# Three one-column scalar operations on VectorE written with two tensor operands instead of a per-partition scalar

**Profile.** The page is one execution under the profiler, slowest core; times in us unless marked ns, Lnnn a source line. Parts: engine busy times, 40 slices in busy tenths (PEclk is TensorE's granted clock), DMA queues, the critical chain, the costliest instruction groups (busy, mean ns, idle before and its releaser), DMA issues. The chain is left out here.

```text
span 228.9 us, 3052 instructions
## 1 busy us (share of the span) xinstructions
PE 125.9 (55%) x847; PEld 95.3 (42%) x860; DVE 191.0 (83%) x352; ACT 133.2 (58%) x199; POOL 124.8 (55%) x131
## 2 busy tenths in 40 slices
PE   0000010000403556692895998999899999667633
PEld 0000000000202236582783776877778686433321
DVE  0299999999999899899799999999999998755240
ACT  2339205943004413392574999898799898955721
POOL 0036397569276878088775794536219572505320
PEclk9999999999999997799799999999999999985555
DMA  4899910500000000000000000000000000000000
GB/s 113 348 399 387 356 49 2 181 0 0 0 0 0 0 0 1 0 4 0 1 0 0 3 0 3 23 4 1 23 3 23 0 27 0 27 0 24 0 23 23
DMA packets 7040, 11.73 MB, mean 51 GB/s; under 512 B 496, under 2 KB 5232, under 8 KB 7024
## 3 DMA queue, kind: packets, MB, share of 16 engines
q1 hardware_dynamic: 7024, 11.54, 14.0%
HBM read 10.49 MB, written 1.05 MB: 50 GB/s over the span
## 5 line engine op out<-in xcount | busy, mean ns | idle before, releaser
L681 PE MATMUL had_ps<-const_sb,hT 128*128 128x128 f32 x256 | 35.7, 285 | 0.0
L600 PE MATMUL up_ps<-wsum,ones 128*128 128x1 f32 x12 | 3.3, 348 | 56.2 <-ACT wg L448 24.8
L270 POOL TENSOR_TENSOR nd<-scan 128x512 f32<-128x512 f32 x16 | 23.5, 1471 | 19.5 <-DVE xk_pl L931 8.7
L681 PEld LDWEIGHTS had_ps<-const_sb,hT 128*128 128x128 f32 x256 | 32.7, 198 | 1.7 <-DVE hT L971 0.4
L326 POOL TENSOR_TENSOR hw_both<-h_sg,lnw_sb 128x1024 f32<-128x1024 f32 x8 | 18.9, 2359 | 14.3 <-issue 6.2
L600 PEld LDWEIGHTS up_ps<-wsum,ones 128*128 128x128 f32 x12 | 3.0, 311 | 56.4 <-issue 56.4
L609 PE MATMUL gate_ps<-wg,q0T 128*128 128x512 bf16 x30 | 10.6, 433 | 17.4 <-DVE q0T L958 12.1
L911 DVE TENSOR_TENSOR_SCAN scan<-decay,ek_pl 128x256 f32<-128x256 f32 x16 | 19.9, 1246 | 0.0
L911 DVE TENSOR_TENSOR_SCAN scan<-decay,ekv_pl 128x256 f32<-128x256 f32 x16 | 18.5, 1157 | 0.2 <-DVE decay L866 0.2
L914 DVE TENSOR_TENSOR_SCAN scan<-ek_pl,decay 128x255 f32<-128x255 f32 x16 | 17.7, 1108 | 0.0
L914 DVE TENSOR_TENSOR_SCAN scan<-ekv_pl,decay 128x255 f32<-128x255 f32 x16 | 16.5, 1032 | 0.0
(11 more groups left out here) (121 smaller groups left out, 420.6 us busy)
## 6 DMA issues: line engine op xcount, KB each, us to landing
stage<-w0g_dram SPq DMA_DIRECT2D x1, 1024.0 KB, 8.7
stage<-w0u_dram SPq DMA_DIRECT2D x1, 1024.0 KB, 10.8
hB_qF<-w0d_dram SPq DMA_DIRECT2D x1, 1024.0 KB, 15.2
hw_both<-w1g_dram SPq DMA_DIRECT2D x1, 1024.0 KB, 17.0
h_sg<-w1u_dram SPq DMA_DIRECT2D x1, 1024.0 KB, 11.5
x_pl<-x_dram SPq DMA_DIRECT2D x1, 1024.0 KB, 13.6
stage<-w1d_dram SPq DMA_DIRECT2D x1, 1024.0 KB, 5.5
out_dram<-x_pl SPq DMA_DIRECT2D x8, 128.0 KB, 1.7
```

The source lines that it names most:

```text
L270: TT(nd[l][:, m], scan[l][:, 0, m], scan[l][:, 1, m], ALU.add).then_inc(both_set[l][m], 1)
L681: last = MM(had_ps[j][:, g * P:(g + 1) * P], src[:, HB * j + g, :], matrix, start=True, stop=True)
```

**Timings so far.**

- median of 3 runs: 231.27 us (230.7 to 231.49)
- the profiled execution: 230.7 us, span 228.9 us
- VectorE busy: 191.0 us, 83% of the span, 352 instructions
- TensorE matmul busy: 125.9 us, 55%
- ScalarE busy: 133.2 us, 58%
- GpSimd busy: 124.8 us, 55%
- mean granted TensorE clock: 0.925
- VectorE busy from 130 to 200 us: 65.25 of 70 us
- VectorE busy from 200 to 229 us: 10.60 of 29 us
- chain that ended last, by engine: TensorE 26%, VectorE 8%, issue 6%, ScalarE 3%

**Reference program.**

```python
# layer 0: per-token scale after a Hadamard rotation of the 1024 hidden values
scale = 127.0 / clip(max(abs(x), axis=-1), EPS)
q = clip(round(x * scale), -128, 127) / scale
# layer 1: RMS norm of the 1024 hidden values, then the same rounding
h = weight * (xf * rsqrt(mean(xf * xf) + RMS_EPS))
s = 127 / clip(max(abs(h)), EPS);  out = (clip(round(h * s), -128, 127) / s) @ qw.T
```

**Patch.** Three instructions on VectorE, each run once per tile on one column of 128 rows, are issued as `tensor_tensor` instead of `tensor_scalar`. The second factor, a column that was given as a per-partition scalar, is given as the second tensor. Operands, results, order and semaphores stay as they are. `TS`, `TT` and `ALU` are the kernel's short names for `nc.vector.tensor_scalar`, `nc.vector.tensor_tensor` and the operation types.

```diff
@@ scale_rotated
                 sc = sF[t % 2]
-                TS(sc[:, 1:2], sc[:, 0:1], sc[:, 1:2], None, ALU.max).then_inc(maxFF, 1)
+                TT(sc[:, 1:2], sc[:, 0:1], sc[:, 1:2], ALU.max).then_inc(maxFF, 1)
                 token_scale(sc, t, 1, 32 * EPS, maxFF, scF, recF)
@@ scale_normed
                 sc = sH[t % 2]
-                TS(sc[:, 3:4], sc[:, 3:4], sc[:, 2:3], None, ALU.mult).then_inc(maxH, 1)
+                TT(sc[:, 3:4], sc[:, 3:4], sc[:, 2:3], ALU.mult).then_inc(maxH, 1)
                 token_scale(sc, t, 3, EPS, maxH, scH, recH)
                 dve.wait_ge(recH, t + 1)
-                TS(sc[:, 7:8], sc[:, 5:6], sc[:, 2:3], None, ALU.mult).then_inc(facH, 1)
+                TT(sc[:, 7:8], sc[:, 5:6], sc[:, 2:3], ALU.mult).then_inc(facH, 1)
```

**Estimate beforehand.** The prediction took VectorE and TensorE to limit each other, the chain mostly on TensorE; seven or eight of 24 savings of 50 to 60 ns (0.4 us) plus a little at the scans gave 0.5 us: 230.8 us, range 230.2 to 231.5.

**Effect.** Change in run time: +2.8%.

The changed kernel takes 237.31 us (median of 4 runs, 237.05 to 239.0) against 231.38 us before (230.7 to 231.51): the ratio is 1.0279, with a 95% interval of 1.0217 to 1.034. It is slower by 5.93 us, where 0.5 us less was forecast. The profiled executions are one each, 230.7 us before and 239.0 us after, so their traces differ by more than the medians (spans of 228.9 and 236.9 us, 8.0 us apart). Three further executions of the changed kernel took 235.95, 237.63 and 239.46 us. On the two chips of the experiments the kernel before ran from 228.06 to 233.09 us, so a small difference is not read here from single times. The ratios and their intervals are taken from the fast executions alone, those within 1.5% of a kernel's fastest, while the medians are over all, so a ratio need not be the quotient of two medians.

The account below looks back on a forecast made before the run.

Parts of the forecast that it names:

- The new form costs about 150 ns, 50 to 60 ns less than the old: 24 one-column VectorE instructions: about 150 ns each with two tensors, against 205, 205 and 214 ns with the scalar in memory.
- 1.2 to 1.4 us of VectorE's time is saved: VectorE, eight tiles, three lines: 50 to 60 ns saved on each of 24 instructions, not all of it on the path.
- With the same order and the same waits: VectorE does the 24 changed instructions in the same order with the same waits; no work is removed.
- TensorE alone holds the chain from 143 to 157 us, so VectorE's time counts there only in part: Middle of the kernel, 143 to 157 us: the chain is TensorE alone, so VectorE done sooner only waits longer.
- The strongest way to slower is TensorE's clock dropping one tile earlier, 233.3 us: Drain: 2.5 us of products between 200 and 206 us would nearly double, about 233.3 us; chance of slower 0.10.

**Why the prediction was wrong.**

**The main cause.** The per-token maximum at L989 reads two tensors from SBUF in its new form, and such a VectorE instruction is held until the GpSimd instruction in flight has ended. In six of eight tiles it starts 0.5 to 0.9 us into GpSimd's 2.35 us multiply and takes 1.50 to 1.88 us instead of 0.20; in one tile the multiply ends at 150.50 us and L989 at 150.52 us. With L989 alone in the new form the kernel took 239.93 us (1.042 times before); with only the other two lines in it, the ratio was 0.9996; with GpSimd's multiply moved behind L989, the maximum fell to 0.14 to 0.15 us in these tiles and the kernel took 232.33 us; with the multiply cut in four, 0.16 to 0.65 us and 231.68 us (one run). The Trainium skill says the same in "SBUF — State Buffer", section "Who interferes with whom": a VectorE instruction with two SBUF inputs contends with a GpSimd instruction that reads SBUF, and the later one is blocked until the first is done. The traces here agree: in the six tiles L989 ends within 0.03 us of GpSimd's multiply.

In the traces the loss is made between the third and the last of the eight maxima: this stretch grew from 65.83 to 72.87 us, by 5.79 us with the maximum alone and by 1.32 us with the other two lines alone, which are held in one tile. The granted clock there was 1.00 in every run. That 2.15 us of the changed kernel's longer trace had arisen ahead of this stretch is not explained.

**"The new form costs about 150 ns, 50 to 60 ns less than the old."** Right for an instruction that is not held: 144 to 160 ns against means of 205 and 214 ns.

**"1.2 to 1.4 us of VectorE's time is saved."** This is the step that failed. The price of a second tensor was read from an instruction at L1006 whose second tensor lies in PSUM, the other on-chip memory of the kernel's tiles (411 ns for 256 columns), and which therefore says nothing of two tensors in SBUF. VectorE's busy time rose from 191.0 to 198.8 us, L989 alone by 9.0 us. The trace of the kernel before showed the behaviour in other instructions that read two tensors from SBUF. VectorE and GpSimd in order of time, before the change:

```profile
174.72 1.69 POOL L274 TENSOR_TENSOR nd<-nd,own 128x512 f32<-128x512 f32 x1
175.26 1.70 DVE L914 TENSOR_TENSOR_SCAN scan<-ek_pl,decay 128x255 f32<-128x255 f32 x1
176.37 0.57 POOL L332 TENSOR_TENSOR sH<-sH,rms_eps 128x1 f32<-128x1 f32 x1
176.88 0.66 DVE L911 TENSOR_TENSOR_SCAN scan<-decay,ek_pl 128x256 f32<-128x256 f32 x1
177.46 0.66 DVE L914 TENSOR_TENSOR_SCAN scan<-ek_pl,decay 128x255 f32<-128x255 f32 x1
```

The same scan at L914 takes 1.70 us when it starts inside GpSimd's addition, which ends at 176.41 us, and 0.66 us when it does not. The hold goes both ways: GpSimd's one-column addition takes 0.57 us, most of it beside the held scan, and 0.19 to 0.20 us in the other tiles.

**"With the same order and the same waits."** The order and the semaphores did stay the same, but the change added a wait that no semaphore shows. The view of waits lists no idle time for it, since VectorE counts as busy while it is held.

**"TensorE alone holds the chain from 143 to 157 us, so VectorE's time counts there only in part."** Wrong for a loss; how much a saving would have counted, no run tested. VectorE was busy 47.6 of 50 us from 130 to 180 us and had almost no slack: between the third and the last maximum it was busy 7.21 us longer after the change, and 7.04 us of that came out in the distance between them. Delays of 1.75 us with no hold, put into the old kernel in the same place, gave 238.88 us.

**"The strongest way to slower is TensorE's clock dropping one tile earlier, 233.3 us."** The drop did come one tile earlier for eight products: they took 1.86 us at 210.72 us, at a granted clock of 0.50 (the lower of the two levels, 1.2 GHz), where the same tile's products had taken 1.05 us. TensorE had waited 1.67, 0.27 and 0.87 us for ScalarE just before. But that is 0.8 us, not 2.5, as the clock was back at 1.00 from 214 to 222 us. From the last maximum to the end the changed kernel was even shorter, 30.87 us at 0.79 against 32.06 us at 0.62. The loss had been made before, between 133 and 206 us. A held instruction was not among the ways to slower that the prediction named.

**What to carry to other kernels.**

Before a VectorE instruction gets a second tensor input in SBUF, look in order of time at what GpSimd does beside it in every tile: a 0.15 us instruction then costs up to what is left of GpSimd's longest instruction. A wide spread between the shortest and the longest instruction of one group, 0.66 and 1.70 us for the same scan, is the mark of such a hold, and a mean hides it. Where two tensors are needed, GpSimd's long instruction can be cut into pieces or started behind the short one; on a nearly full engine, as VectorE was here, a delay can pass on almost whole, whatever engine the chain names. And where the end of a kernel varies with the granted clock, compare the stretch in which the change acts before the whole times.

**What the runs showed of the hardware.**

- A one-column `tensor_tensor` on VectorE, both inputs in SBUF, takes 144 to 160 ns beside an idle GpSimd, and the per-partition scalar form 205 to 214 ns in the mean; the scalar form is not lengthened beside GpSimd's multiply (L989 in that form took at most 215 ns in every run).
- The hold ends with the GpSimd instruction in flight: with 0.73 us quarters back to back, the one-column instruction slipped in after the current one, at 0.16 to 0.65 us.
- Reductions of VectorE over one SBUF tensor are not held: 1202 to 1211 ns for 1024 columns in six tiles, all of them wholly inside GpSimd's multiply.
